# A mixture-of-experts LSTM in a vision kernel: state formed in the gates' layout and turned once, by group

**Trace summary.** One profiled execution on the slowest core, in us unless ns is written; L12 is line 12 of the kernel. 1 busy time (PEld: TensorE's weight loads), 2 busy tenths in 40 slices (PEclk: granted clock), 3 DMA queues, 4 the chain that ended last, 5 costly groups with the idle time before them and its releaser, 6 DMA issues.

```text
span 654.0 us, 20409 instructions
## 1 busy us (share of the span) xinstructions
PE 606.5 (93%) x8240; PEld 277.9 (42%) x8240; DVE 506.5 (77%) x1686; ACT 298.7 (46%) x862; POOL 235.7 (36%) x544
## 2 busy tenths in 40 slices
PE   6966973859999999999999999999999999999997
PEld 2433642544344444444444444444444444444443
DVE  0675879785888888888888888887888888888886
ACT  1322862432444445444544444444544454445443
POOL 1370000001444444444444444444444444444443
PEclk9977795767999999999999999999999999999999
DMA  8940000003111211211122211111112121111120
GB/s 297 382 176 2 2 1 2 3 5 64 51 51 58 61 56 55 51 55 50 55 53 63 63 54 54 51 54 50 54 55 66 55 59 50 55 51 54 51 64 19
DMA packets 34254, 41.67 MB, mean 64 GB/s; under 512 B 7256, under 2 KB 19816, under 8 KB 34160
## 3 DMA queue, kind: packets, MB, share of 16 engines
q1 hardware_dynamic: 34160, 40.37, 20.0%
HBM read 39.12 MB, written 1.25 MB: 62 GB/s over the span
## 4 chain that ended last, share of the span: by engine, by line
PE 84%; DVE 8%; issue 3%; ACT 3%; DMA 2%; SPq 0%; POOL 0%; DVEq 0%; POOLq 0%
PE quad L397 29%; PE quad L384 27%; PE quad L405 10%; PE quad L431 4%; PE quad L407 4%; PE quad L268 2%; PE quad L275 1%; DVE mix L649 1%; PE quad L341 1%; PE quad L334 1%; PE quad L310 1%; ACT w L488 1%; DVE bn L673 1%; DVE work L649 1%; DMA work<-in_patches_dram 1%
## 5 line engine op out<-in xcount | busy, mean ns | idle before, releaser
L947 POOL TENSOR_TENSOR hc<-work 128x128 f32<-128x128 f32 x256 | 124.6, 487 | 341.0 <-issue 194.3
L397 PE MATMUL quad<-w,h 128*32 128x512 f16 x3072 | 243.3, 384 | 0.7 <-DVE h L861 0.5
L384 PE MATMUL quad<-w,xm 128*32 128x512 f16 x3072 | 235.2, 383 | 0.6 <-DVE xm L871 0.6
L560 ACT ACTIVATE work<-quad 128x384 f32<-128x384 f32 (+1 forms) x512 | 182.0, 381 | 107.4 <-PE quad L397 107.4
L832 DVE SCALAR_TENSOR_TENSOR work<-work 128x256 f32<-128x256 f32 x256 | 117.7, 460 | 48.8 <-ACT work L560 48.7
L565 ACT ACTIVATE work<-quad 128x128 f32<-128x128 f32 x256 | 71.0, 277 | 154.3 <-PE quad L407 143.5
L397 PEld LDWEIGHTS quad<-w,h 128*32 128x32 f16 x3072 | 72.4, 94 | 133.9 <-DVE h L849 59.8
L861 DVE TENSOR_TENSOR h<-work,h 128x128 f16<-128x128 f32 x256 | 75.4, 295 | 28.5 <-DVE work L856 2.3
L953 POOL TENSOR_TENSOR mix<-hc 128x64 f32<-128x64 f32 x256 | 90.0, 352 | 20.1
L384 PEld LDWEIGHTS quad<-w,xm 128*32 128x32 f16 x3072 | 65.5, 96 | 61.4 <-DVE xm L871 29.7
L405 PE MATMUL quad<-cst,work 128*128 128x128 f32 x256 | 84.2, 329 | 0.3 <-ACT work L560 0.3
(11 more groups left out here) (139 smaller groups left out, 332.9 us busy)
## 6 DMA issues: line engine op xcount, KB each, us to landing
work<-scr_c SPq DMA_DIRECT2D x64, 256.0 KB, 3.2
work<-scr_m SPq DMA_DIRECT2D x64, 128.0 KB, 3.3
work<-in_patches_dram SPq DMA_DIRECT2D x4, 768.0 KB, 10.1
mix<-in_patches_dram SPq DMA_DIRECT2D x4, 768.0 KB, 11.2
w<-in_w_in_dram SPq DMA_DIRECT2D x1, 2048.0 KB, 13.3
mix<-in_w_in_dram SPq DMA_DIRECT2D x1, 2048.0 KB, 18.6
w<-in_w_hid_dram SPq DMA_DIRECT2D x1, 2048.0 KB, 19.3
out_dram<-h SPq DMA_DIRECT2D x16, 64.0 KB, 3.0
```

Of the source, the lines that this page charges most:

```text
L384: pe.matmul(gates(g, par)[32 * q:32 * q + 32], xm[:, par, part, 32 * e:32 * e + 32], w16[:, e, w, :], start=n == 0, stop=False)
L397: m = pe.matmul(gates(g, par)[32 * q:32 * q + 32], h16[:, 1 - par, part, 32 * e:32 * e + 32], w16[:, e, w, :], start=False, stop=n == 2)
L560: act.activation(gt[:, g, gates], gate_bank[g][par][:, gates], ACT.Tanh, scale=unscaled).then_inc(pair[ready][g], 1)
L947: pool.tensor_tensor(hc[:, cols], hs[:, par, cols], cst_s[:, half, in_half * SEQ + g * HALF:in_half * SEQ + (g + 1) * HALF], ALU.mult).the ...
```

**Old kernel.**

| | before |
|---|---|
| median of 3 runs | 661.87 us |
| profiled execution | 655.75 us, span 654.0 us |
| TensorE (PE) busy | 606.5 us, 93% |
| VectorE (DVE) busy | 506.5 us, 77% |
| ScalarE (ACT) busy | 298.7 us, 46% |
| GpSimd (POOL) busy | 235.7 us, 36% |
| chain that ended last | PE 84%, DVE 8%, issue 3%, ACT 3% |

**Task.**

```python
# after patch embedding and windowed attention, h is (128 images, 16 patches, 128 channels)
x = layernorm(h)
logits = x @ router_w + router_b; top_vals, top_idx = top_k(logits, 2); rw = softmax(top_vals)
# for each of 2 choices and 8 experts: x where the token chose that expert, 0 elsewhere
def step(carry, xt):                 # scan over the 128 images, batch of 16 patches
    h, c = carry
    i, f, g, o = split(xt @ Wi + h @ Wh + b, 4)
    c = sigmoid(f) * c + sigmoid(i) * tanh(g)
    h = sigmoid(o) * tanh(c)
    return (h, c), h @ Wo + bo
y = sum over choices and experts of mask * rw * out
out = h + y
```

**Change tried.** The state is formed by VectorE where the gates lie, with sequences on partitions: tanh of the cell is taken from SBUF before any turning, the product with the output gate is made there, and the product alone is turned by TensorE (one transpose for each group and step, not two). ScalarE casts the turned state to float16 as the high half; VectorE forms the low half from PSUM and that. VectorE also forms the state times the routing weights, from PSUM, which GpSimd did from a float32 copy in SBUF; that copy is no longer made. GpSimd keeps the sum over the choices. The orders of the queues of TensorE, ScalarE and VectorE change as shown; on TensorE the first input pass of each bank is issued ahead of the turn that precedes the rest, and each output matmul is one slot later. A wait keeps the turned state in PSUM until the weighted state has been formed from it.

```diff
# TensorE
             def turn(g, s):
 
-                pe.wait_ge(pair["o_ready"][g], s + 1)
-                pe.transpose(turned[g][:, 0:P], gt[:, g, 3 * P:4 * P], ident)
-                pe.wait_ge(pair["c_ready"][g], s + 1)
-                pe.transpose(turned[g][:, P:2 * P], gt[:, g, 4 * P:5 * P], ident).then_inc(pair["tr_ready"][g], 1)
+                pe.wait_ge(pair["row_ready"][g], s + 1)
+                if s > 0:
+                    pe.wait_ge(pair["hc_done"][g], s)
+                pe.transpose(turned[g][:, 0:P], h_row[:, g, :], ident).then_inc(pair["tr_ready"][g], 1)
...
-            for s in range(IMAGES):
-                t, u, par, end = s // UNROLL, s % UNROLL, s % 2, s == IMAGES - 1
-                if not end:
-                    from_inputs(0, s + 1, 1 - par, (0, 1))
-                from_hidden(1, s, par)
-                if not end:
-                    from_inputs(0, s + 1, 1 - par, (2,))
+            from_inputs(0, 0, 0, (0,))
+            for s in range(-1, IMAGES):
+                if s > UNROLL:
+                    t, e = (s - UNROLL - 1) // UNROLL, (s - UNROLL - 1) % UNROLL
+                    output(t, e)
                 if s == 0:
                     pe.wait_ge(S["bias_added"], 2)
-                turn(0, s)
-                if t > 0:
-                    output(t - 1, u)
-                if not end:
-                    from_inputs(1, s + 1, 1 - par)
-                    from_hidden(0, s + 1, 1 - par, (0,))
-                turn(1, s)
-                if not end:
-                    from_hidden(0, s + 1, 1 - par, (1, 2))
+                if s >= 0:
+                    turn(0, s)
+                par = (s + 1) % 2
+                if s + 1 < IMAGES:
+                    from_inputs(0, s + 1, par, (1, 2))
+                    from_hidden(0, s + 1, par)
+                    from_inputs(1, s + 1, par, (0,))
+                if s + 2 < IMAGES:
+                    from_inputs(0, s + 2, 1 - par, (0,))
+                if s >= 0:
+                    turn(1, s)
+                if s + 1 < IMAGES:
+                    from_inputs(1, s + 1, par, (1, 2))
+                    from_hidden(1, s + 1, par)
+            output(BODIES - 2, EXPERTS - 1)
...
# ScalarE
             def cell_tanh(g, s):
+                act.wait_ge(pair["c_ready"][g], s + 1)
+                act.activation(thc[:, g, :], gt[:, g, 4 * P:5 * P], ACT.Tanh, scale=0.5
+                               ).then_inc(pair["thc_ready"][g], 1)
+
+            def state_high(g, s):
                 act.wait_ge(pair["tr_ready"][g], s + 1)
-                act.activation(thc[:, g, :], turned[g][:, P:2 * P], ACT.Tanh, scale=0.5
-                               ).then_inc(pair["thc_ready"][g], 1)
+                act.activation(h16[:, s % 2, 0, g * HALF:(g + 1) * HALF], turned[g][:, 0:P], ACT.Copy
+                               ).then_inc(pair["h_ready"][g], 1)
...
-                par = s % 2
+                par, end = s % 2, s == IMAGES - 1
+                gate_tanh(0, s, par, IFG, "ifg_ready")
                 gate_tanh(0, s, par, O, "o_ready")
+                if s > 0:
+                    state_high(1, s - 1)
+                cell_tanh(0, s)
                 gate_tanh(1, s, par, IFG, "ifg_ready")
-                cell_tanh(0, s)
+                if not end:
+                    state_high(0, s)
                 gate_tanh(1, s, par, O, "o_ready")
                 cell_tanh(1, s)
-                if s < IMAGES - 1:
-                    gate_tanh(0, s + 1, 1 - par, IFG, "ifg_ready")
...
# VectorE
-            def hidden_high(g, s, par):
+            def state_row(g, s):
 
                 dve.wait_ge(pair["thc_ready"][g], s + 1)
-                dve.scalar_tensor_tensor(out=h16[:, par, 0, cols(g)], in0=turned[g][:, 0:P], scalar=1.0,
-                                         in1=thc[:, g, :], op0=ALU.add, op1=ALU.mult
-                                         ).then_inc(pair["h_ready"][g], 1)
-
-            def hidden_low(g, s, par):
-
-                dve.wait_ge(pair["hc_done"][g], s + 1)
-                dve.scalar_tensor_tensor(out=hs[:, par, cols(g)], in0=turned[g][:, 0:P], scalar=1.0,
-                                         in1=thc[:, g, :], op0=ALU.add, op1=ALU.mult
-                                         ).then_inc(pair["hid_ready"][g], 1)
+                dve.scalar_tensor_tensor(out=h_row[:, g, :], in0=gt[:, g, 3 * P:4 * P], scalar=1.0, in1=thc[:, g, :],
+                                         op0=ALU.add, op1=ALU.mult).then_inc(pair["row_ready"][g], 1)
+
+            def state_low(g, s):
+
                 dve.wait_ge(pair["h_ready"][g], s + 2)
-                dve.wait_ge(pair["hid_ready"][g], s + 1)
-                dve.tensor_tensor(h16[:, par, 1, cols(g)], hs[:, par, cols(g)], h16[:, par, 0, cols(g)],
+                dve.tensor_tensor(h16[:, s % 2, 1, cols(g)], turned[g][:, 0:P], h16[:, s % 2, 0, cols(g)],
                                   ALU.subtract).then_inc(pair["low_ready"][g], 1)
+
+            def weighted_state(g, s):
+
+                half, in_half = s // 2 % 2, s % 2
+                dve.wait_ge(pair["c_in"][half], (s // 4 + 1) * 16)
+                if s == IMAGES - 1:
+                    dve.wait_ge(pair["tr_ready"][g], s + 1)
+                dve.wait_ge(pair["mixed"][g], s + 1)
+                dve.tensor_tensor(hc[:, cols(g)], turned[g][:, 0:P],
+                                  cst_s[:, half, in_half * SEQ + g * HALF:in_half * SEQ + (g + 1) * HALF],
+                                  ALU.mult).then_inc(pair["hc_done"][g], 1)
...
+                end = s == IMAGES - 1
+                state_row(0, s)
+                if s > 0:
+                    weighted_state(1, s - 1)
                 products(1, s)
-                hidden_high(0, s, par)
+                if not end:
+                    state_low(0, s)
                 cell(1, s)
-                hidden_low(0, s, par)
                 if s + 2 < IMAGES:
                     masked_input(s + 2)
-                hidden_high(1, s, par)
-                hidden_low(1, s, par)
-                if s < IMAGES - 1:
+                state_row(1, s)
+                if not end:
                     products(0, s + 1)
                     cell(0, s + 1)
-                if u == 0 and t >= 2:
-                    add_output(t - 2)
+                    state_low(1, s)
+                weighted_state(0, s)
+                if s % UNROLL == 0 and s >= 2 * UNROLL:
+                    add_output(s // UNROLL - 2)
                 if s in (1, 2):
                     add_biases(s + 1)
+            weighted_state(1, IMAGES - 1)
...
# GpSimd
-            def weighted_state(g, s):
-
-                par, half, in_half = s % 2, s // 2 % 2, s % 2
-                cols = slice(g * HALF, (g + 1) * HALF)
-                if g == 0:
-                    pool.wait_ge(pair["c_in"][half], (s // 4 + 1) * 16)
-                pool.wait_ge(pair["low_ready"][g], s + 2)
-                if g == 1 and s < IMAGES - 1:
-                    pool.wait_ge(pair["c_ready"][0], s + 2)
-                pool.wait_ge(pair["mixed"][g], s + 1)
-                pool.tensor_tensor(hc[:, cols], hs[:, par, cols],
-                                   cst_s[:, half, in_half * SEQ + g * HALF:in_half * SEQ + (g + 1) * HALF],
-                                   ALU.mult).then_inc(pair["hc_done"][g], 1)
-                pool.wait_ge(pair["hc_done"][g], s + 1 + 2)
-                by_choice = hc[:, cols].rearrange("p (e k b) -> p e k b", k=2, b=PATCHES)
+            def mixed_state(g, s):
+
+                pool.wait_ge(pair["hc_done"][g], s + 1)
+                by_choice = hc[:, g * HALF:(g + 1) * HALF].rearrange("p (e k b) -> p e k b", k=2, b=PATCHES)
...
```

More of the change, by code:

```diff
@@ L129, in vit_moe_lstm_kernel @@
         cst_s = work[:, 16 * P:16 * P + 4 * SEQ].rearrange("p (h n) -> p h n", h=2)
-        hs = work[:, 25 * P:25 * P + 2 * SEQ].rearrange("p (a n) -> p a n", a=2)
+        h_row = work[:, 25 * P:27 * P].rearrange("p (g n) -> p g n", g=2)
         thc = work[:, 29 * P:31 * P].rearrange("p (g n) -> p g n", g=2)
@@ L150, in vit_moe_lstm_kernel @@
             ckT_ready scr_stored m_in c_in gates_ready ifg_ready o_ready prod_ready c_ready tr_ready thc_ready
-            h_ready hid_ready low_ready hc_done mixed""".split()
+            row_ready h_ready low_ready hc_done mixed""".split()
         pair = {n: [sem(f"{n}{z}") for z in range(2)] for n in names}
@@ L234, in _ @@
                         load_masks(n, half)
-                        sp.wait_ge(pair["hc_done"][1], s + 2 + 2)
+                        sp.wait_ge(pair["hc_done"][1], s + 2)
                         load_weights(n, half)
@@ L416, in _ @@
                 pe.wait_ge(pair["ckT_ready"][z], ROUNDS)
-            from_inputs(0, 0, 0)
-            from_inputs(1, 0, 0)
-            from_hidden(0, 0, 0)
             def output(t, e):
@@ L570, in _ @@
             act.reg_load(unscaled, unscale.bitcast(I32)[0:1, :])
```

(36 more changed lines are left out.)

**After the run.** The changed kernel took 642.98 us (median of 6 runs, 635.49 to 647.74), against 661.93 us before (6 runs, 661.17 to 663.16). The profiled execution took 642.09 us, with a span of 639.9 us.

A forecast was written before the change was run, and what follows sets the result against it. TensorE was taken to bound the scan: 3.85 us a step less 0.34 for two transposes gives about 3.5, but the recurrence (3.5 to 3.7) comes to bind, so 3.70; 128 steps save 19 us, giving 643 us, range 628 to 660.

The forecast's parts named there:

- the price of a transpose: On TensorE: 0.17 us to the next transpose and 0.20 to the next matmul, so two fewer save at least 0.34 us.
- the sum of the loop: Recurrence of one group through TensorE, VectorE and ScalarE, its listed pieces said to make 3.5 to 3.7 us a step.
- TensorE's own time: TensorE's work in a scan step after losing two transposes: about 3.5 us, from 3.85 before.
- the allowance for waits: In a scan step: the 0.20 us between TensorE's 3.5 us and the forecast 3.70, because the recurrence comes to bind.
- the time per step: One of the scan's 128 steps: forecast at 3.70 us, 0.15 less than before, saving 19 us in all.
- the recurrence as what comes to bind: In the scan, the dependency chain from step to step, with a cast added, limits the gain: 3.5 to 3.7 us.
- the 0.6 us for hand-overs: In the recurrence's chain: passing work between engines, taken as some 0.6 us together.
- the two stalls that the prediction named: In the queues: a cast behind the other group's tanh on ScalarE, and the second group's transpose some 0.2 us late.
- the input passes cover the cast: On TensorE between a group's transpose and its state passes: input matmuls hide most of the cast of about 0.3 us.
- the feared slower kernel: In the scan: fixed orders put casts and low halves behind other work, 3.95 us a step, 675 us; chance of slower 0.12.
- nothing changes before the scan: In the stages ahead of the scan's 128 steps: claimed to keep their time, so no saving there.

**Why the prediction was right, and which of its steps were not.**

The prediction was 643 us with a range of 628 to 660 us; the kernel took 642.98 us. The number is right, but the price of a transpose behind it was too high and the sum of the loop was added up wrongly. TensorE's own time was put 0.11 us a step too low (3.5 against 3.61), and the allowance for waits 0.10 too high (0.20 against 0.10). That the two cancel to within 0.01 us was luck.

**Right: TensorE's time is what the change shortens, and the time per step.** It was 3.85 us before with a forecast of 3.70; the trace has 3.71. Over 128 steps that is 18 us, and the scan from its first state pass to the end became 19.1 us shorter in the profiles.

**The main cause: two fewer transposes in each step on a TensorE that is nearly always at work.** With one dummy transpose put beside each real one, and the change otherwise whole, the kernel took 658.4 us, 0.9955 of the time before, and 3.83 us a step against 3.85. With two beside each it took 684.6 us and 4.05 us a step, 0.22 more for two further ones of 0.11. Worked out from these steps, TensorE's work fell by about 0.22 us, its waits grew from about 0.02 to 0.10 us, and 0.14 us a step were left as the gain. Everything else that the change does (cast on ScalarE, less work on GpSimd, other order of rounds) is in both of these kernels. It had to be there for the path to work, but all of it together comes out 0.02 us a step apart from before once the same number of transposes is run. Whether its parts each do nothing, or help and cost alike, no run shows. The products on VectorE, for one, went from 460 to 427 ns while GpSimd's busy time fell from 235.7 to 110.4 us.

**Wrong: the worth of a transpose.** I took 0.17 us from the distance between two transposes and 0.20 to the next matmul, so at least 0.34 us for two. Much of these distances belongs to going over from the float16 passes to a float32 transpose and back, which one remaining transpose pays just the same: one alone adds 0.26 us, two add 0.37, three 0.48 (402.04 to 402.52 in the kernel with two dummies). The two that went were worth 0.18 us where they stood in the trace before, and 0.22 by the dummies: between a half and two thirds of the forecast. TensorE's work in a step is 3.61 us (4.05 less four dummies of 0.11), not the 3.5 that I had.

The Trainium skill, "TensorE: Matmul & The Clock Gate", section "The mechanism", says that a weight load is pulled ahead of running matmuls when it goes to other rows of the array or to the background buffer. The trace agrees for a transpose right behind another: in the kernel with one dummy the second weight load starts at 402.85 us, 0.10 before its matmul. Behind the float16 passes, which use 32 columns each, the load comes no earlier than the matmul. In the kernel before, the load starts at 403.42 us and the transpose at 403.43, 0.10 us after the 0.22 that the pass begun at 403.11 needs, though the output gate that it turns had been ready since 402.84.

**Half right: the recurrence as what comes to bind.** The prediction summed a loop from turn to turn, through cast, state passes, gates, products, cell, tanh and product, and gave it 3.5 to 3.7 us. Its terms as listed add up to 3.79 us, so the stated loop did not follow from them; the 0.6 us for hand-overs among them came from no row. The timeline of the changed kernel has the loop nevertheless in that size. From the first group's turn (403.25) to the point where its next row could be turned (406.71 and a hand-over of 0.06) it is 3.52 us. The second group has no slack: its row is done at 405.08 and its turn starts at 405.14.

That row is not alone in setting the time. When each turn took the state formed a step earlier, which takes tanh and row off the path to the turn, the step stayed at 3.71 us and the kernel at 640.5 us. The timeline of the changed kernel shows a second path that ends at the same turn. The second group's products, begun at 403.56 us, hold up the first group's low half; behind it come the second group's cell, the masked input and the input pass in front of the turn:

```profile
403.94 0.28 DVE L861 TENSOR_TENSOR h<-quad,h 128x128 f16<-128x128 f32 x1
404.14 0.28 DVE L845 SCALAR_TENSOR_TENSOR work<-work 128x128 f32<-128x128 f32 x1
404.34 0.41 DVE L882 TENSOR_TENSOR xm<-xT,work 127x512 f16<-127x512 f16 x1
...
404.79 0.29 DVE L855 SCALAR_TENSOR_TENSOR work<-work 128x128 f32<-128x128 f32 x1
404.81 0.10 PEld L384 LDWEIGHTS quad<-w,xm 128*32 128x32 f16 x4 [0.37 <-DVE xm L882]
```

From the pair of input passes at 404.54 to the turn at 405.14 it is 0.60 us here, and 0.54 in the kernel with one dummy, whose masked input is made in time (402.25 to 402.79). The other 0.03 us of wait are at the low half: 0.79 us from the state passes to the output (405.84 to 406.63), where the dummy kernel has 0.76. Together that is nearly the 0.10. Of the two stalls that the prediction named, the cast behind the other group's tanh does not show (0.31 us from turn to cast, 403.25 to 403.56), and the lateness before the second group's turn is these 0.06 us, not 0.2. So a step lasts 3.71 us because TensorE has 3.61 us of work and waits for VectorE in the rest, on a loop that runs through gates, products and cell. The first steps of the scan bear this out. They have no output matmul and so 0.3 us less for TensorE, yet they take 3.65 us and not 3.4 (also when each turn takes the older state), and each pair of dummies adds only 0.10 to 0.12 us to them: there a loop binds, not TensorE. That the order of VectorE's queue makes the masked input late is read from the timeline; no run moved it.

**Right: the input passes cover the cast.** Between a turn and the state passes lie two input passes, 403.45 to 403.89 us in the trace after, and the state passes follow at once. The cast ends at 403.84, so it is covered with next to nothing to spare. VectorE is busy for 82.42 us in 100, where 82.02 were before and about 85 forecast; in a step that is 3.06 us, where it was 3.15.

**Right: the feared slower kernel is real, but for other orders.** I had given 675 us to queues that put casts and low halves behind other work. The change's own queues don't do that. With TensorE's passes and turns in the order of before, the new data path took 804.5 us; with the second group's cast and low half moved ahead of the first group's work it still took 794.7 us. There the first group's gates wait for the second group's turn, and the second group's products wait behind the first group's row, so that two chains of 1.6 and 1.8 us run one after the other. The old data path in the new order took 834.2 us, as its state passes start 0.97 us after the turn, with a tanh and a product between, where the order covers 0.44. The path and its orders go together: in none of these three kernels did one of them gain anything without the other. What the old order costs with VectorE's queue fitted too was not measured.

**Right, as far as the runs tell: nothing changes before the scan.** The profiled execution after reached the scan 5.0 us later than the one before, with a granted clock of 0.50 against 0.68 in the windows from 140 to 160 us. But the profiled execution of before was an unusually short one, 655.75 us where its timed runs took 661.17 to 663.16. The kernel of before with only the scan's orders changed has the same stages ahead and made its first state pass at 158.2 us, against 152.8 in that execution and 157.8 in the changed kernel. Runs of either kernel spread with the mean clock: the changed one from 635.49 us (0.951) to 647.74 us (0.937), the one before, in later runs, from 657.2 (0.953) to 666.7 (0.940). So the 5.0 us are not put down to the change.

**What to carry to other kernels.**

Price an instruction that is to go by the spacing of the row with it and without it, not by its distance to both neighbours: where it stands beside another of its kind, the cost of going over to that kind stays. A data path and the orders of the in-order queues are one design; check what each order leaves between a producer and its consumer (here 0.44 us for a cast of 0.28 with its hand-overs) before one is kept and the other changed. And a forecast that lands on the number may still have two wrong terms: adding dummy work once and then once more, and looking whether each addition costs its full price, tells whether the engine or a loop binds.

**What the runs showed of the hardware that was not expected.**

- A 128x128 float32 transpose beside another adds 0.11 us; alone between float16 passes of four 32-column matmuls it adds 0.26 us, and starts 0.10 us after the pass before it is through.
- Output matmuls that take 0.32 us on TensorE (406.63 to 406.95) cost a step only 0.06 us: 3.65 without them and 3.71 with them after the change, 3.79 and 3.85 before it.
- TensorE counted as busy for 100 of 100 us in the changed kernel although two more transposes a step (0.22 us of work) lengthened the step by only 0.12: matmul records overlap (a pair of input passes is recorded as 0.61 us and adds 0.44), and so waits of 0.1 us in a step don't show in the busy time.
- Queue orders that don't fit cost more than any part of the work: 4.90 to 5.21 us a step, against 3.71 and 3.85, with the instructions of the changed kernel or of the one before.
